# Attention: the projection's third output tile in four column groups of 64 tokens

## What was changed

`pj2` is computed in four column groups: each has the weights of the 32 real features and a quarter of the tokens (64), and writes its own 32 partitions of the tile. So the tile holds each value once. VectorE adds it to x with four instructions of 32 partitions and 64 tokens instead of one of 128 partitions and 256 tokens. The third tile of x2 gets a DRAM tensor of its own, `x2r`, stored by a transfer of its own behind `spread` of the next batch. The MLP loads it four times into the four groups of 32 partitions. The counts of the semaphores follow.

```diff
--- before.py
+++ after.py
@@ -787,7 +787,7 @@
         def sem(name):
             return sems.enter_context(nc.semaphore(name))
 
-        TH = T // 2
+        TH, TQ = T // 2, T // 4
         xs = [keep["xs"][:, p] for p in range(2)]
         Gb = [sb(f"Gb{p}", [128, W]) for p in range(2)]
         zT = sb("zT", [128, TH])
@@ -908,15 +908,22 @@
                     return
                 p, s = m[1] % 2, bass.ds(number(m), 1)
                 sp.wait_ge(x2_sb, at(m, 3, 3))
-                sp.dma_start(dram["x2"][s].rearrange("o r k t -> (o r) k t"), x2s[p][:]).then_inc(x2_out[p], 16)
+                sp.dma_start(dram["x2"][s].rearrange("o r k t -> (o r) k t"), x2s[p][:, 0:2]).then_inc(x2_out[p], 16)
+
+            def store_rest(m):
+                if m is None:
+                    return
+                p, s = m[1] % 2, bass.ds(number(m), 1)
+                sp.wait_ge(x2_sb, at(m, 3, 3))
+                sp.dma_start(dram["x2r"][s].rearrange("o r (q t) -> o q r t", q=4), x2s[p][:, 2, 0:TQ]).then_inc(x2_out[p], 16)
 
             for p in range(2):
-                sp.sem_inc(x2_out[p], 16)
+                sp.sem_inc(x2_out[p], 32)
 
             def body(batch, centre):
                 if centre[0] is None and centre[1] == B - 1:
                     for p in range(2):
-                        sp.wait_ge(x2_out[p], 32)
+                        sp.wait_ge(x2_out[p], 64)
                     load_pair(sp, dram, (None, 0), keep["xp"], keep["xf"], pair_in)
                 load(batch(3))
                 if fixed(centre, 0):
@@ -926,6 +933,7 @@
                 keep_x1(batch(0))
                 put_reciprocals(batch(-1))
                 spread(batch(-1))
+                store_rest(batch(-2))
                 if fixed(centre, B):
                     head()
 
@@ -1285,10 +1293,17 @@
                 q = m[1] % 2
                 if k == 0:
                     dve.wait_ge(keep_in[q], uses(m, 16, 16))
-                    dve.wait_ge(x2_out[q], uses(m, 16, 16))
+                    dve.wait_ge(x2_out[q], uses(m, 32, 32))
                 dve.wait_ge(pj_mm, at(m, 3, k + 1))
-                nc.vector.scalar_tensor_tensor(x2s[q][:, k], rb[f"pj{k}"][:, 0:T], vector(keep["gate"], m, 2 * GT, k), x1k[q][:, k],
-                                               ALU.mult, ALU.add).then_inc(x2_sb, 1)
+                gate = vector(keep["gate"], m, 2 * GT, k)
+                if k < 2:
+                    ins = nc.vector.scalar_tensor_tensor(x2s[q][:, k], rb[f"pj{k}"][:, 0:T], gate, x1k[q][:, k], ALU.mult, ALU.add)
+                else:
+                    for c in range(4):
+                        r = slice(REST * c, REST * c + REST)
+                        ins = nc.vector.scalar_tensor_tensor(x2s[q][r, 2, 0:TQ], rb["pj2"][r, 0:TQ], gate[r], x1k[q][r, 2, TQ * c:TQ * c + TQ],
+                                                             ALU.mult, ALU.add)
+                ins.then_inc(x2_sb, 1)
 
             def body(batch, centre):
                 copy_turned(batch(0), 1)
@@ -1473,7 +1488,12 @@
                 o, c = take(f"pj{k}", centre), slice(k * R, k * R + R)
                 terms = [(w, x, g) for g in range(4) for w, x in ((wph, oh), (wph, ol), (wpl, oh))]
                 for n, (w, x, g) in enumerate(terms):
-                    mm = nc.tensor.matmul(o[:, 0:T], w[:, g, c], x[:, g], start=(n == 0), stop=(n == 11))
+                    if k < 2:
+                        mm = nc.tensor.matmul(o[:, 0:T], w[:, g, c], x[:, g], start=(n == 0), stop=(n == 11))
+                    else:
+                        for q in range(4):
+                            mm = nc.tensor.matmul(o[REST * q:REST * q + REST, 0:TQ], w[:, g, 2 * R:2 * R + REST], x[:, g, TQ * q:TQ * q + TQ],
+                                                  start=(n == 0), stop=(n == 11), skip_group_check=True)
                 mm.then_inc(pj_mm, 1)
 
             def body(batch, centre):
@@ -1537,11 +1557,13 @@
 
 def load_pair(sp, dram, m, xp, xf, landed):
 
-    sp.dma_start(xp[:], dram["x2"][bass.ds(number(m) * 2, 2)].rearrange("b r k t -> r k b t")).then_inc(landed, 16)
+    sp.dma_start(xp[:, 0:2], dram["x2"][bass.ds(number(m) * 2, 2)].rearrange("b r k t -> r k b t")).then_inc(landed, 16)
+    for q in range(4):
+        sp.dma_start(xp[REST * q:REST * (q + 1), 2], dram["x2r"][bass.ds(number(m) * 2, 2)].rearrange("b r t -> r b t")).then_inc(landed, 16)
     QT = 2 * T // 4
     for q in range(4):
         b, rows = bass.ds(number(m) * 2 + q // 2, 1), slice(REST * q, REST * (q + 1))
-        sp.dma_start(xf[rows], dram["x2"][b, rows, 2, (q % 2) * QT:(q % 2 + 1) * QT].rearrange("b r t -> (b r) t")).then_inc(landed, 16)
+        sp.dma_start(xf[rows], dram["x2r"][b, :, (q % 2) * QT:(q % 2 + 1) * QT].rearrange("b r t -> (b r) t")).then_inc(landed, 16)
 
 
 def mlp(nc, io, dram, keep, out, sems):
@@ -1598,7 +1620,7 @@
                 fr, back = batch(1), batch(-1)
                 if fixed(fr, 2):
                     for p in range(2):
-                        sp.wait_ge(keep["x2_out"][p], 16 * NP + 16)
+                        sp.wait_ge(keep["x2_out"][p], 32 * NP + 32)
                 if fr is not None and not fixed(fr, 1):
                     load(fr)
                 if back is not None:
@@ -1614,7 +1636,7 @@
             def head():
                 sp.wait_ge(keep["av_mm"], 4 * B)
                 for p in range(2):
-                    sp.wait_ge(keep["x2_out"][p], 48)
+                    sp.wait_ge(keep["x2_out"][p], 96)
                 load((None, 1))
 
             def rest():
@@ -1635,7 +1657,7 @@
                 if mid is not None:
                     p = mid[1] % 2
                     wait(pool, y_out[p], uses(mid, 96, 0))
-                    pool.wait_ge(x_in[p], uses(mid, 80, 80))
+                    pool.wait_ge(x_in[p], uses(mid, 144, 144))
                     for k in range(2):
                         pool.wait_ge(yt_sb, at(mid, 6, 2 * k + 2))
                         nc.gpsimd.tensor_tensor(ys[p][:, k], yt[:, k], xp[p][:, k], ALU.add)
@@ -1654,7 +1676,7 @@
 
             def squares(fr):
 
-                act.wait_ge(x_in[fr[1] % 2], uses(fr, 80, 80))
+                act.wait_ge(x_in[fr[1] % 2], uses(fr, 144, 144))
                 x = xp[fr[1] % 2].rearrange("r k b t -> r k (b t)")
                 nc.scalar.activation(sq[:, 0:2], x[:, 0:2], ACT.Square)
 
@@ -1914,7 +1936,8 @@
     dram = {
         "A": nc.dram_tensor("skew_d", (B, D * D), F32, kind="Internal").ap(),
         "recs": nc.dram_tensor("recs_d", (4, 4 * T), F32, kind="Internal").ap(),
-        "x2": nc.dram_tensor("x2_d", (B, R, KT, T), F32, kind="Internal").ap(),
+        "x2": nc.dram_tensor("x2_d", (B, R, KT - 1, T), F32, kind="Internal").ap(),
+        "x2r": nc.dram_tensor("x2r_d", (B, REST, T), F32, kind="Internal").ap(),
     }
     with ExitStack() as ctx:
         def sb(name, shape, dt=F32):
```

## What the kernel has to compute

```python
o = jnp.einsum('bhqk,bhkd->bhqd', attn, v)
o = o.transpose(0, 2, 1, 3).reshape(B, N, D)      # 256 tokens x 288
o = o @ proj_w.T + proj_b
x = x + gate_msa[:, None, :] * o
h2 = modulate(rmsnorm(x, g2, D), scale_mlp, shift_mlp)
m = jax.nn.gelu(h2 @ fc1_w.T + fc1_b, approximate=True) @ fc2_w.T + fc2_b
x = x + gate_mlp[:, None, :] * m
```

## Where the time went without the edit

| what | value |
|---|---|
| median of 3 runs | 1335.1 us (1334.62 to 1337.68) |
| the profiled execution's own time | 1339.08 us |
| its span in the profile | 1337.4 us |
| mean granted TensorE clock | 0.978 of full speed |
| PE busy | 1258.3 us (94%), 11871 matmuls |
| PEld busy | 719.0 us (54%) |
| DVE busy | 1029.1 us (77%), 2358 instructions |
| ACT busy | 885.6 us (66%), 1760 instructions |
| POOL busy | 302.6 us (23%) |
| DMA | 71033 packets, 100.44 MB |

### Profiler output for the unedited kernel

How to read it: one execution, slowest core, us unless ns; L and a number is a source line. 1 busy time by engine, 2 the same in 40 slices (tenths; PEclk the granted TensorE clock), 3 DMA queues, 4 the chain that set the end, 5 groups by cost and what they waited for, 6 DMA issues and landing times.

```text
span 1337.4 us, 33646 instructions
## 1 busy us (share of the span) xinstructions
PE 1258.3 (94%) x11871; PEld 719.0 (54%) x11871; DVE 1029.1 (77%) x2358; ACT 885.6 (66%) x1760; POOL 302.6 (23%) x342
## 2 busy tenths in 40 slices
PE   6999868999999999999999999799999999999997
PEld 5788634555555555555555555444444444444443
DVE  3598467898989999899998999577667676666763
ACT  3488237687877878778787787755655655555562
POOL 3188311121111122111122121101212112121121
PEclk8699988999999999999999999999999999999999
DMA  7432102223132232322223121221121111211111
GB/s 163 126 101 76 31 30 66 96 80 117 59 115 82 91 103 71 115 82 92 98 76 116 66 91 66 82 67 45 45 86 45 44 43 43 77 53 43 43 45 36
DMA packets 71033, 100.44 MB, mean 75 GB/s; under 512 B 20152, under 2 KB 48984, under 8 KB 70872
## 3 DMA queue, kind: packets, MB, share of 16 engines
q1 hardware_dynamic: 70968, 99.57, 24.0%
HBM read 57.06 MB, written 23.07 MB: 60 GB/s over the span
## 4 chain that ended last, share of the span: by engine, by line
PE 81%; DVE 7%; issue 3%; DMA 3%; ACT 3%; SPq 1%; POOL 0%; DVEq 0%; POOLq 0%; ACTq 0%
PE scores L1835 17%; PE ring L1423 9%; PE ring L1476 8%; PE heads_out L1464 8%; PE scores L1848 7%; PE heads_out L1848 7%; PE scores L1452 5%; PE ring L1436 5%; PE scores L612 3%; PE ring L1861 2%; PE ring L1405 2%; PE ring L1393 2%; PE scores L649 1%; DVE x2s L1290 1%; DMA gk<-kg_in 1%
## 5 line engine op out<-in xcount | busy, mean ns | idle before, releaser
L971 ACT ACTIVATE pt<-scores 128x1024 f32<-128x1024 f32 x256 | 263.4, 1031 | 144.2 <-PE scores L1452 142.7
L1652 ACT ACTIVATE g<-scores,b1s 128x512 f32<-128x512 f32 x144 | 98.5, 686 | 124.9 <-PE scores L1835 124.3
L1423 PE MATMUL ring<-wh,hha 128*128 128x432 f16 x384 | 135.0, 352 | 29.7 <-DVE hha L1174 29.1
L1765 DVE CAST gh<-g 128x512 f16<-128x512 f32 x144 | 70.5, 490 | 114.6 <-ACT g L1652 114.1
L1835 PE MATMUL scores<-hh,wh 128*128 128x512 f16 x432 | 151.5, 381 | 3.0 <-DVE hh L1755 2.4
L1464 PE MATMUL heads_out<-pt,va 128*32 128x256 f32 x2048 | 137.5, 386 | 2.4 <-ACT OT L980 2.4
L1767 DVE TENSOR_TENSOR pt<-g,gh 128x512 f16<-128x512 f32 x144 | 115.7, 804 | 4.9
L1835 PE MATMUL scores<-hh,wl 128*128 128x512 f16 x288 | 109.8, 381 | 0.0
L1835 PE MATMUL scores<-hl,wh 128*128 128x512 f16 x288 | 109.8, 381 | 0.0
L1476 PE MATMUL ring<-oh,wh 128*128 128x256 f16 x384 | 106.0, 276 | 0.2 <-DVE ol L1280 0.2
L1476 PE MATMUL ring<-oh,wl 128*128 128x256 f16 x384 | 105.1, 274 | 0.0
(11 more groups left out here) (270 smaller groups left out, 3136.0 us busy)
## 6 DMA issues: line engine op xcount, KB each, us to landing
recs<-recs_d SPq DMA_DIRECT2D x128, 128.0 KB, 2.7
xs<-x_in SPq DMA_DIRECT2D x32, 384.0 KB, 3.2
x1k<-x SPq DMA_DIRECT2D x32, 384.0 KB, 2.9
x_d<-x2s SPq DMA_DIRECT2D x32, 384.0 KB, 2.4
y_out<-ys SPq DMA_DIRECT2D x32, 256.0 KB, 2.8
Gb<-G SPq DMA_DIRECT2D x64, 96.0 KB, 3.0
xp<-x_d SPq DMA_DIRECT2D x8, 768.0 KB, 4.8
pt<-x_d SPq DMA_DIRECT2D x8, 768.0 KB, 4.5
```

The costliest lines, as they stand in the source:

```text
L971: nc.scalar.activation(pt[hp % 4][:].rearrange("p e k t -> p (e k t)"), SP[hp % 2][:].rearrange("p e n -> p (e n)"), ACT.Exp).then_inc(p_s ...
L1423: mm = nc.tensor.matmul(o[:, 0:432], x[p][:, k, 128 * t:128 * t + 128], w[:, k, c], start=(n == 0), stop=(n == 6))
L1652: nc.scalar.activation(g[j % 3][:], H1[j % 3][:], ACT.Gelu_apprx_tanh, bias=b1[:, j:j + 1], scale=1.0 / WS).then_inc(g_sb, 1)
L1765: nc.vector.tensor_copy(gh[:, j], g[j % 3][:]).then_inc(gh_sb, 1)
```

## On the chip

The edit cost 3.1% of the run time.

The changed kernel takes 1376.5 us (median of 4 runs, 1374.8 to 1377.7) against 1334.9 us before: a ratio of 1.0309, 95% interval 1.0286 to 1.0332. That is 41.7 us slower, where 1340.5 us with a range up to 1347 was forecast.

What follows compares the result with a forecast made beforehand. VectorE, which TensorE awaits at each slot's end, was taken as the bound: 4 to 6 us for the additions, perhaps a microsecond or two for addresses, about 1 us back, on 1334.9 us: 1340.5 us, between 1335 and 1347.

Steps and rivals of the forecast that it cites:

- what bounds the kernel there: End of each attention slot: TensorE waits for VectorE's `hha` and `stk`, so a shorter third tile only lengthens the `hha` wait.
- The strongest way to the other side: VectorE's lateness only follows TensorE: 0.8 us off each slot, some 25 us, giving 1310 us; chance of faster 0.13.
- the transfers cost nothing that shows: Smaller store, and nine MLP load transfers rather than five, all issued well ahead: nothing put on them.
- The 1 us or so that the last batch's shorter projection was to give back: Last batch's projection, inside the MLP: the only place TensorE's shorter tile counts, about 1 us back.
- a 64-wide one is about 0.13 us by a straight line: VectorE's x2 addition, priced between 32-wide (0.09 us) and 256-wide (0.40 us); perhaps 0.15 with the gate's address.
- the sum at 4 to 6 us: Four additions at 0.53 to 0.60 us replace 0.40 ahead of `stk`: 0.13 to 0.20 us times about 30 slots.
- the gate's addresses: Computed for each short VectorE addition: perhaps 0.15 instead of 0.13 us each; slice addresses may add a microsecond or two more.

## Looking back

### Why the prediction was wrong

**The main cause.** The kernel is 41.7 us slower for two reasons. A slot (one pass of the attention loop) ends with TensorE waiting twice for VectorE: for `hha`, ahead of the first QKV tile, and then for `stk`, ahead of the transposes. VectorE's four short additions take 1.19 us where the long one took 0.40, and they stand ahead of `stk` in every slot; with the old third tile put back and the four additions kept, the kernel took 1359.1 us against 1335.4, so they cost 23.7 us. The other 17 to 18 us come from TensorE's clock: in that kernel, and in the changed one with twelve more matmuls ahead of the short tile (1358.6 us), the slots in the middle stay at a whole clock, while the changed kernel (1376.5 us) has slots at 0.87 to 0.93 of it.

**Right: what bounds the kernel there.** The prediction said that TensorE's end of a slot waits for VectorE, so that the shorter third tile would only lengthen a wait. The tile fell from 1.49 to 0.60 us, and the idle time ahead of the next QKV tile rose from 0.59 to 1.58 us. With the four additions in both kernels, a slot at a whole clock lasts 21.89 us with the old tile and 21.89 to 22.1 with the short one: no gain at all. The strongest way to the other side, 25 us off because VectorE only follows TensorE, is ruled out by the same two kernels.

**Right: the transfers cost nothing that shows.** With the short tile, the new stores and loads, and one addition of 64 tokens in place of four the kernel took 1334.4 us against 1335.4, ratio 0.9993 (0.9976 to 1.0011). In the changed kernel the MLP's part of the span is 459.9 us against 461.3. The 1 us or so that the last batch's shorter projection was to give back may be in that difference; no run parts it.

**Wrong, the first step that failed: "a 64-wide one is about 0.13 us by a straight line".** It was put at 0.13 to 0.15 us, four at 0.53 to 0.60, and the sum at 4 to 6 us. The additions hold VectorE for 0.30 us each, and cost 23.7 us. About a third of the gap between 0.53 to 0.60 and 1.19 us is a bad line: one end was a 32-wide instruction without a factor for each partition (0.09 us from start to start), the other a 256-wide one with such a factor, the gate. A single 64-wide addition over 128 partitions, with the gate, took 0.19 us. That it is the factor, and not that the addition reads PSUM, is in the trace of the kernel before (timeline, DVE; `ring` is PSUM, `ab` and `gate` are such factors):

```profile
609.72 0.41 DVE L1134 TENSOR_SCALAR ms<-ring 128x256 f32<-128x256 f32 x1
610.05 1.21 DVE L1280 TENSOR_TENSOR ol<-OT,oh 128x1024 f16<-128x1024 f32 x1
...
612.36 0.42 DVE L1147 TENSOR_TENSOR rv<-ru,ry 128x256 f32<-128x256 f32 x1
612.70 0.18 DVE L1241 TENSOR_TENSOR hr<-hr,gv 128x32 f32<-128x32 f32 x1
...
614.32 0.48 DVE L1159 SCALAR_TENSOR_TENSOR h<-x,ab,rs 128x256 f32<-128x256 f32 x1
614.72 0.48 DVE L1290 SCALAR_TENSOR_TENSOR x2s<-ring,gate,x1k 128x256 f32<-128x256 f32 x1
615.11 0.18 DVE L1227 TENSOR_TENSOR hv<-hu,hy 128x32 f32<-128x32 f32 x1
```

From start to start, 256 elements without the factor take 0.33 us out of PSUM (`ms`) and 0.34 out of SBUF (`rv`); with it they take 0.40 out of SBUF (`h`) and 0.39 with a PSUM source (`x2s`). So some 0.06 us go with the factor, and the source makes no difference that these rows show. The Trainium skill, page "VectorE: DVE Perf Modes", section on the TRN2 errata, gives 120 cycles plus one for each element at 0.96 GHz for PSUM sources, against 58 for SBUF sources: an estimate by it is 0.19 us for 64 elements and 0.39 us for 256 out of PSUM. The additions measure that, 0.19 and 0.40, but the rows without a factor do not: 0.33 us for 256 elements out of PSUM where an estimate by the page's rule is 0.39, and 0.22 to 0.23 us for a 128x144 instruction out of PSUM where it is 0.275. Here the rows decide, and the agreement of the additions does not show that their source sets the price.

**Wrong, the larger part: the price of going from one group of 32 partitions to the next.** The prediction had none; it put a little on the gate's addresses instead (0.13 to 0.15 us each, and a microsecond or two in all). No run shows that term: with the gate in a fixed column, and so with no address to work out, the four still took 1.19 us. With all four on the same 32 partitions they took 0.76 us, and over all 128 partitions 0.77. So 4 x 0.19 = 0.77 us is size, and 0.42 us is the change of group. The slots at a whole clock say the same: 21.07 us before, 21.46 with the four over 128 partitions, 21.89 with the four in their own groups. The Trainium skill, page "VectorE: DVE Perf Modes", section "Two Vector instructions with no wait between them", says that an instruction is held until all earlier ones have finished when its inputs or output start in another group of 32 partitions than those before it. The traces agree: the changed kernel's additions last 0.26 to 0.30 us and follow every 0.30 on average, with no overlap; on the same partitions they last 0.26 us and follow every 0.19.

**Wrong, a term that was missing: TensorE's clock.** The prediction let the shorter tile turn into idle time of TensorE and priced that at nothing. Each slot now has 1.58 us of idle time (the wait for `hha`), a QKV tile of 1.3 us, and 1.11 us of idle time again (the wait for `stk`). In nine slots the granted clock is 0.87 or 0.93, TensorE starts behind the second wait at 1.2 GHz, and the slot lasts 1.2 to 2.7 us longer; the sum is 15.3 us. With the first wait but not the second (one addition in place of four), and with the second and at most 0.58 us ahead of the QKV tile (old tile, or twelve more matmuls), slots in the middle have 1.00. So the shorter tile, worth nothing by itself, costs 17 to 18 us as soon as the additions are slow: 1376.5 - 1358.6 = 18 us and 1376.5 - 1359.1 = 17 us.

**What stays open.** Which slots fall. In the changed kernel's trace the low stretches are three pairs and three single slots, and they start 112.5 to 112.7 us apart, each time in the fifth slot behind the last start: at 285.90, 398.39, 510.84, 623.54, 736.11 and 848.61 us. Where the four additions ran over 128 partitions, or all on the first 32, and the second wait was 0.8 us at most, it is every second slot from about 420 us on, 44.4 us apart. No run here tells what sets this rhythm.

### What to carry to other kernels

When a tile is cut into groups of partitions for one engine, price the other engines' work per group before counting the gain: here four additions of a quarter of the tokens took three times as long as one of all, about half of the excess for the fixed part of each instruction and half for changing the group of 32 partitions. Take the fixed part from an instruction of the same kind with the same operands, here a factor for each partition, not from the shortest one in the trace. Time saved on an engine that waits right behind it is not free of effect either: several short idle times close together can halve TensorE's clock, so look at the granted clock slot by slot, and not only at its mean.

### What the runs showed of the hardware

- A VectorE addition of 64 elements from PSUM with a per-partition factor holds the engine for 0.19 us on 32 or on 128 partitions, and for 0.30 us when the one in front of it was on another group of 32 partitions.
- 48 matmuls of 32 columns over 64 tokens, in four column groups, start within 0.4 us: groups of four follow every 0.03 to 0.06 us.
- A factor for each partition adds some 0.06 us to a VectorE instruction of 256 elements: 0.39 to 0.40 us from start to start against 0.33 to 0.34, with a PSUM source or from SBUF alone.
- In the profiled executions TensorE's clock stayed whole, slot after slot of 21 to 22 us, with one wait of 1.58 us, with one of 1.11 us, and with 0.58 and 1.11 us; it fell in some slots with 1.58 and 1.11 us, 1.3 us of work apart. Shortening the second wait from 1.1 to 0.66 us, at the same first wait, made low-clock slots more frequent, not fewer. In that kernel (all additions on the first 32 partitions) one slot runs on at full speed behind its waits and the next at half; timeline, PE:

```profile
617.94 1.06 PE L1453 MATMUL ring<-id,stk 128*128 128x128 f16 x16 [0.66 <-DVE stk L1265]
...
639.38 1.89 PE L1453 MATMUL ring<-id,stk 128*128 128x128 f16 x16 [0.66 <-DVE stk L1265]
```
